# Attention in slots of two heads with a written-out order, and head sums that multiply high and low parts in one matmul

## The edit

A slot is now two heads of one batch, eight slots `s` to a batch pair. One maximum, one reciprocal, one normalisation (GpSimd) and one pair of high and low copies of the transposed probabilities serve both heads; exponentials stay one per head. The bank pairs for scores and for transposes are each one tensor. The order of all work of each engine is written out in `body` instead of coming from the lists per step, and the context tiles `cT_*` have two copies.

The sums are formed per head: the stationary side holds high and low values of the head side by side (64 + 64 columns), the moving side high and low probabilities (112 + 112), over 3 tiles of rows: 6 matmuls a slot, before 9. The low quadrants are added to the high one afterwards: ScalarE copies the low-values quadrant across partitions, VectorE adds and writes the sum into the same bank. The high copy of a piece of an expert weight moves from GpSimd to ScalarE.

```diff
+            def scores(p, last, s):
+                ...
+                wait(pe, exp_ready, 16 * p + 2 * s)
+                for n, (q, k) in enumerate(((q_hi, k_hi), (q_lo, k_hi), (q_hi, k_lo))):
+                    for half in range(2):
+                        rows = slice(64 * half, 64 * half + 64)
+                        mm = pe.matmul(S_BANKS[0:N, half, 0:ME], q[rows, m, i, :], k[i][rows, m, :],
+                                       start=(n == 0), stop=(n == 2))
+                mm.then_inc(scores_made, 1)
+            def turn_probs(p, s):
+                pe.wait_ge(probs_ready, 8 * p + s + 1)
+                wait(pe, pT_ready, 8 * p + s)
+                for e in range(2):
+                    for kt in range(KT):
+                        mm = pe.transpose(PT_BANKS[0:KR, e, kt * N:(kt + 1) * N],
+                                          probs[:, 2 * (s % 2) + e, kt * KR:(kt + 1) * KR], ident[0:N, 0:N])
+                mm.then_inc(pT_made, 1)
-                    wait(pe, o_ready, a)
-                    vh, vl, cols = v_hi[i], v_lo[i], slice(m * 128, (m + 1) * 128)
-                    pt = [t[:, j % 2, :, :, :].rearrange("p t e n -> p t (e n)") for t in (pT_hi, pT_lo)]
-                    product(O_BANK[:, 0:N2],
-                            [(v[:, kt, cols], w[:, kt, :]) for kt in range(KT)
-                             for v, w in ((vh, pt[0]), (vh, pt[1]), (vl, pt[0]))]).then_inc(o_made, 1)
+            def sums(p, s):
+                ...
+                wait(pe, o_ready, 8 * p + s)
+                for e in range(2):
+                    for kt in range(KT):
+                        mm = pe.matmul(O_BANK[:, e * N2:(e + 1) * N2],
+                                       v_both[i][:, kt, 2 * m + e, :, :].rearrange("p l d -> p (l d)"),
+                                       pT[:, s % 2, kt, e, :, :].rearrange("p l n -> p (l n)"),
+                                       start=(kt == 0), stop=(kt == KT - 1))
+                mm.then_inc(o_made, 1)
+            def copy_cross(p, s):                                # ScalarE
+                act.wait_ge(o_made, 8 * p + s + 1)
+                act.activation(o_cross[:], o_parts(O_BANK)[64:128, :, 0, :], ACT.Copy).then_inc(cross_ready, 1)
+            def add_cross(p, s):                                 # VectorE
+                dve.wait_ge(cross_ready, 8 * p + s + 1)
+                dve.tensor_tensor(o_most[:], o_parts(O_BANK)[0:DH, :, 1, :], o_cross[:], ALU.add).then_inc(most_ready, 1)
+            def add_most(p, s):                                  # VectorE
+                dve.wait_ge(most_ready, 8 * p + s + 1)
+                for e in range(2):
+                    mm = dve.tensor_tensor(o_sum[DH * e:DH * e + DH, :], o_parts(O_BANK)[0:DH, e, 0, :],
+                                           o_most[:, e, :], ALU.add)
+                mm.then_inc(sum_ready, 1)
+            def high_of_sums(p, s):                              # ScalarE
+                act.wait_ge(sum_ready, 8 * p + s + 1)
+                act.activation(oT_hi[s // 4][:, s % 4, :], o_sum, ACT.Copy).then_inc(o_hi_ready, 1)
+            def low_of_sums(p, s):                               # VectorE
+                dve.wait_ge(o_hi_ready, 8 * p + s + 1)
+                dve.tensor_tensor(oT_lo[s // 4][:, s % 4, :], o_sum, oT_hi[s // 4][:, s % 4, :].bitcast(F32),
+                                  ALU.subtract).then_inc(o_ready, 1)
+            def maximum(p, s):
+                dve.wait_ge(scores_made, 8 * p + s + 1)
+                dve.tensor_reduce(neg_max[:, 2 * s:2 * s + 2], S_BANKS[0:N, :, 0:M], AX.X, ALU.max,
+                                  negate=True).then_inc(max_ready, 1)
```

An extract of TensorE's written-out order:

```diff
+                turn_probs(p, 2)
+                run(p, last, "c10")
+                scores(p, last, 4)
+                sums(p, 1)
+                run(p, last, "v21")
+                run(p, last, "k31")
+                turn_probs(p, 3)
+                scores(p, last, 5)
+                run(p, last, "xt1")
+                run(p, last, "k20")
+                sums(p, 2)
```

More of the change, by code:

```diff
@@ L37, with names_of, count_of @@
 UNIT_BANKS = 3
[L38 to L52, removed]
-    if last:
[L54 to L62, removed]
+PROLOGUE = ["c00", "c10", "k00", "k10", "k20", "k30", "v00", "xt0", "xt1", "v10", "q0", "c01", "c11"]
+UNITS = ["v20", "k01", "k21", "q1", "k11", "c00", "v01", "v11", "w1", "xt0", "c10", "v21", "k31", "xt1", "k20",
+         "k00", "k10", "k30", "v00", "q0", "w0", "v10", "c01", "c11"]
+NEXT = {"k00", "k10", "k20", "k30", "v00", "v10", "q0", "xt0", "xt1", "c00", "c10", "c01", "c11"}
+def names_of(p, last):
+    if last:
+        return [{"c01": "t0", "c11": "t1"}.get(u, u) for u in UNITS if u not in NEXT or u in ("c01", "c11")]
+    return [u for u in UNITS if u != "w1" or not isinstance(p, int) or p > 0]
+def count_of(p, last, name, kinds):
     def among(names):
@@ L188, in build @@
         first_logits = sb("first_logits", [128, TC * 2 * E])
-        bank = [top.enter_context(nc.psum_tensor(f"bank{i}", [128, 512], F32)) for i in range(8)]
+        banks = [top.enter_context(nc.psum_tensor(f"banks{i}", [128, 2, 512], F32)) for i in range(4)]
+        bank = [banks[i // 2][:, i % 2, :] for i in range(8)]
         weights_in = [None, sem("weights_in1")]
@@ L263, in attention @@
         x_res = [sb(f"x_res{i}", [N, D]) for i in range(2)]
-        S_BANK, PT_BANK, O_BANK, U_BANK = bank[0:2], bank[2:4], bank[4], bank[5:8]
+        S_BANKS, PT_BANKS, O_BANK, U_BANK = banks[0], banks[1], bank[4], bank[5:8]
+        o_sum = O_BANK[:, N:N2]
         x_loaded = sem("x_loaded")
@@ L507, in _ @@
             add_bout(1, 1)
-            def body(p, last):
[L510 to L532, removed]
-                    elif last and s in (10, 12, 14):
-                        split_piece(p, s // 2 - 5)
-                    elif s in (8, 10, 13) and not last and not (isinstance(p, int) and p == 0):
-                        split_piece(p - 1, (8, 10, 13).index(s))
@@ new lines, in run @@
+            def run(p, last, name):
+                if name in names_of(p, last):
+                    split_values(name, batch_in(name), split_count(p, last, name), *v_count(p, last, name))
+            def body(p, last):
+                first = isinstance(p, int) and p == 0
+                normalise(p, 0)
+                if last:
+                    split_piece(p - 1, 0)
+                run(p, last, "v20")
+                if last:
+                    first_rstd_of()
+                if not last:
+                    rstd_of(p + 2)
+                normalise(p, 1)
+                if last:
+                    split_piece(p - 1, 1)
+                    split_piece(p - 1, 2)
+                run(p, last, "v01")
+                normalise(p, 2)
+                run(p, last, "v11")
+                normalise(p, 3)
+                normalise(p, 4)
+                run(p, last, "v21")
+                if not first and not last:
+                    split_piece(p - 1, 0)
+                if not first:
+                    add_bout(0, p + 1)
+                normalise(p, 5)
+                if last:
+                    split_piece(p, 0)
+                    split_piece(p, 1)
+                if not first and not last:
+                    split_piece(p - 1, 1)
+                normalise(p, 6)
+                if last:
+                    split_piece(p, 2)
+                run(p, last, "v00")
+                normalise(p, 7)
+                if not first and not last:
+                    split_piece(p - 1, 2)
+                if not first:
+                    add_bout(1, p + 1)
+                run(p, last, "v10")
@@ L621, in body @@
-            def body(p, last):
-                for s in range(16):
-                    slot(p, last, s, True)
+                unit(n + 1, name, batch_in(name), U_BANK[n % UNIT_BANKS], n_v, (n_v - 1) % 2)
+            def copy_cross(p, s):
[4 more added lines that the diff above has]
+                act.activation(oT_hi[s // 4][:, s % 4, :], o_sum, ACT.Copy).then_inc(o_hi_ready, 1)
@@ new lines, in body @@
+            def body(p, last):
+                first = isinstance(p, int) and p == 0
+                if not first:
+                    high_of_probs(p - 1, 6)
+                run(p, last, "v20")
+                run(p, last, "k01")
+                exponential(p, 0, 0)
+                if not first:
+                    high_of_probs(p - 1, 7)
+                exponential(p, 0, 1)
+                if last:
+                    hi_of_piece(p - 1, 0)
+                if not first:
+                    copy_cross(p - 1, 6)
+                run(p, last, "k21")
+                run(p, last, "q1")
+                if not first:
+                    high_of_sums(p - 1, 6)
+                run(p, last, "k11")
+                exponential(p, 1, 0)
+                if not first:
+                    copy_cross(p - 1, 7)
+                exponential(p, 1, 1)
+                if last:
```

(267 more changed lines are left out.)

379 lines of the change are left out of this document (153 added, 226 removed).

## What the kernel has to compute

```python
def xattn(x, context, Wq, Wk, Wv, Wout, bout):       # 32 batches, 112 rows, 375 context rows
    q = (x @ Wq).reshape(b, n, 8, 64)
    k = (context @ Wk).reshape(b, m, 8, 64)
    v = (context @ Wv).reshape(b, m, 8, 64)
    attn = softmax(einsum('bihd,bjhd->bhij', q, k) * 64 ** -0.5)
    return einsum('bhij,bjhd->bihd', attn, v).reshape(b, n, 512) @ Wout + bout

x = x + xattn(layernorm(x), ctx, Wq, Wk, Wv, Wout, bout)
x = x + moe_ffn(layernorm(x), ...)                   # 8 experts, top 2, and a shared expert
```

## Baseline

| | before |
|---|---|
| time, median of 3 | 1225.27 us (1224.22 to 1228.04) |
| profiled execution: its time, its span | 1226.41 us, 1224.7 us |
| PE busy (share of the span), matmuls | 1154.2 us (94%), 7710 |
| DVE busy, instructions | 747.3 us (61%), 2149 |
| ACT busy, instructions | 671.3 us (55%), 1743 |
| POOL busy, instructions | 761.5 us (62%), 805 |

### Profiler output for the unedited kernel

How to read it: one execution, slowest core, us unless ns; L and a number is a source line. 1 busy time by engine, 2 the same in 40 slices (tenths; PEclk the granted TensorE clock), 3 DMA queues, 4 the chain that set the end, 5 groups by cost and what they waited for, 6 DMA issues and landing times. The chain is left out here.

```text
span 1224.7 us, 27649 instructions
## 1 busy us (share of the span) xinstructions
PE 1154.2 (94%) x7710; PEld 1007.1 (82%) x7710; DVE 747.3 (61%) x2149; ACT 671.3 (55%) x1743; POOL 761.5 (62%) x805
## 2 busy tenths in 40 slices
PE   5989999999999999999999778999899999999997
PEld 4778888888888888888888667888688888888886
DVE  4667777787777777777877735666544333433332
ACT  4667776677676677677767443343133334334332
POOL 4778878977897897789779744556303333333233
PEclk9999999999999999999999888999899999999999
DMA  4213232233213232321322329222328335333761
GB/s 133 85 34 107 60 114 82 84 94 104 90 55 121 75 103 74 112 84 53 125 75 94 114 92 325 88 89 77 105 83 238 57 59 154 58 57 57 219 191 20
DMA packets 103410, 123.78 MB, mean 101 GB/s; under 512 B 19680, under 2 KB 71600, under 8 KB 103344
## 3 DMA queue, kind: packets, MB, share of 16 engines
q1 hardware_dynamic: 82512, 99.00, 25.1%
q0 software_dynamic: 11760, 15.15, 6.9%
q10 hardware_dynamic: 9072, 8.78, 2.5%
HBM read 74.14 MB, written 49.68 MB: 101 GB/s over the span
## 5 line engine op out<-in xcount | busy, mean ns | idle before, releaser
L512 POOL TENSOR_TENSOR probs<-probs,inv_sum 112x375 f32<-112x375 f32 x256 | 208.4, 815 | 91.7 <-DVE inv_sum L741 91.7
L599 ACT ACTIVATE probs<-bank,neg_max 112x375 f32<-112x375 f32 x256 | 147.0, 574 | 124.7 <-DVE neg_max L729 121.5
L1453 DVE TENSOR_TENSOR hT_lo<-bank,hT_hi 128x512 fp32r<-128x512 f32 x91 | 62.9, 691 | 219.3 <-ACT hT_hi L1223 210.5
L1185 POOL DMA_INDIRECT out<-stage,to_row x48 | 74.9, 1561 | 191.2 <-ACT stage L1231 140.6
L729 DVE TENSOR_REDUCE neg_max<-bank 112x1 f32<-112x375 f32 x256 | 127.7, 540 | 32.7 <-PE bank L877 32.3
L756 DVE TENSOR_TENSOR pT_lo<-bank,pT_hi 125x336 fp32r<-125x336 f32 x256 | 129.5, 506 | 28.0 <-ACT pT_hi L614 21.8
L906 PE MATMUL bank<-ident,probs 112*125 112x112 f32 x768 | 138.0, 289 | 7.3 <-POOL probs L512 7.3
L906 PEld LDWEIGHTS bank<-ident,probs 112*125 112x125 f32 x768 | 106.4, 190 | 41.9 <-issue 24.5
L1217 ACT ACTIVATE stage<-bank 128x512 f32<-128x512 f32 x91 | 54.3, 597 | 144.3 <-PE bank L1522 122.8
L478 POOL TENSOR_TENSOR v_lo<-v_raw,v_hi 125x512 fp32r<-125x512 f32 x96 | 123.4, 1285 | 7.5
L614 ACT ACTIVATE pT_hi<-bank 125x336 fp32r<-125x336 f32 x256 | 113.2, 442 | 14.1 <-PE bank L906 14.1
(11 more groups left out here) (267 smaller groups left out, 3337.9 us busy)
## 6 DMA issues: line engine op xcount, KB each, us to landing
w_split_scratch<-stage SPq DMA_DIRECT2D x16, 1536.0 KB, 6.1
ring<-w_split_scratch SPq DMA_DIRECT2D x16, 1536.0 KB
stage<-in_L_ffn_W SPq DMA_DIRECT2D x48, 256.0 KB, 3.2
ctx_in<-in_ctx SPq DMA_DIRECT2D x32, 281.2 KB
xg<-x_sorted_scratch ACTq DMA_DIRECT2D x63, 136.0 KB
x_in<-in_x SPq DMA_DIRECT2D x16, 224.0 KB, 4.0
x_res<-in_x SPq DMA_DIRECT2D x32, 112.0 KB, 3.0
x_scratch<-x SPq DMA_DIRECT2D x32, 112.0 KB, 1.9
```

The source lines that it names most:

```text
L512: pool.tensor_tensor(probs[:, s % 4, :], probs[:, s % 4, :], inv_sum[:, s:s + 1].to_broadcast([N, M]), ALU.mult).then_inc(probs_ready, 1)
L599: act.activation(probs[:, s % 4, :], S_BANK[s % 2][0:N, 0:M], ACT.Exp, bias=neg_max[:, s:s + 1], accum_out=row_sum[:, s:s + 1]).then_inc(e ...
```

## Forecast, written ahead of the run

TensorE was taken to set the pace in the steady attention, busy 233.76 of 240 us. 1225.3 - 42.6 (sums) - 5 (transposes) + 12 (new waits) = 1190 us, range 1170 to 1222.

## Measured

The edit saved 2.8% of the run time.

The changed kernel takes 1193.06 us (median of 9 runs, 1190.86 to 1197.46) against 1227.68 us for the kernel before, timed on the same chips (10 runs): 34.6 us less. The ratio is 0.9719, with a 95% interval of 0.970 to 0.9739. The profiled execution took 1197.39 us, a little over the median, with a span of 1195.7 us; the difference between the two traces is therefore 29.0 us, not 34.6 us.

What follows compares the result with a forecast made beforehand.

Steps and rivals of the forecast that it cites:

- Three matmuls at 0.111 us, 42.6 us: TensorE's sums per two-head slot: 6 matmuls instead of 9, saving 0.33 us per slot, 42.6 us over 128 slots.
- 5 us from transposes of probabilities issued six in a row: TensorE: transposes six in a row instead of three and three save 5 us at changes between kinds of work.
- VectorE has room: VectorE per slot: additions cost 0.6 us more, wide operations return about 0.45; near 4.2 of about 5.0 us, throughput allows the gain.
- 12 us for new waits: Shared score banks, transpose banks not taken in turn, sum bank held through five steps, some 3 us: 12 us charged.

## Looking back

### Why the prediction was right

The prediction was 1190 us, by 42.6 us for three matmuls fewer per slot, 5 us for transposes, and 12 us charged for new waits. The kernel took 1193.06 us. **The main cause of the measured gain is that TensorE, busy 97 to 98% of the steady attention, issues six matmuls per slot of two heads for the weighted sums instead of nine: with three matmuls per slot put back (issued twice, all else unchanged) the kernel took 1230.76 us, 37.7 us more.** The new slots and order are the condition for it: in the old steps the new sums with their additions took 1227.35 us, level with the kernel before. Which part of the new arrangement makes the room, the written-out order itself, the operations of GpSimd and ScalarE on two heads at once, the weight copies moved from GpSimd to ScalarE, or the second copies of the context tiles, was not separated.

Term by term:

- *Three matmuls at 0.111 us, 42.6 us.* Right in kind, 3.4 us too large. In the traces the sums fell from 8.23 to 5.78 us per pair of batches, times 16 pairs 39.2 us, 0.102 us per matmul left out. A matmul keeps its distance whether its stationary side holds 128 columns of high values or 64 high and 64 low ones: six new sums started at 298.72 us and the next work at 299.38, 0.11 us for each.
- *5 us from transposes of probabilities issued six in a row.* Wrong, and small. They take 5.34 us per pair, before 5.40; together with everything else that isn't a sum or idle the time went from 33.24 to 33.40 us per pair. The transposes of context and x took 0.14 us more per pair and the projections 0.07.
- *VectorE has room: 4.2 of 5.0 us per slot, after 0.6 us more for the additions and 0.45 us less by operations on two heads at once.* The total is right: 200.13 of 240 us is 83%, and busy time per slot went from 4.00 to 4.17 us. Both parts were too large. With nine matmuls and no additions in the new slots VectorE was busy 3.68 us per slot, so the new sums cost 0.50 us and the new slots gave back 0.32. The prediction took durations, but neighbouring operations overlap: with maximum, reciprocal and subtraction issued per head again VectorE got only 0.16 us more per slot, and the kernel took 1196.60 us, which its interval doesn't tell from the changed kernel.
- *12 us for new waits on banks shared by two heads and on the sum bank held through five dependent steps.* The place was wrong. In the steady stretch idle time fell, from 1.04 to 0.88 us per pair, and leaving the additions out altogether moved the period by 0.04 us and the time by 4.1 us. The loss lies at the end of the attention: the last pair and what follows it up to the experts take 9.4 us more than before, 71.7 against 62.3 us. Up to the last scores the two kernels are nearly level, 43.9 us before and 44.5 after; behind the last scores it is 18.4 against 27.2 us. The two stretches of the traces, before and after, with the busy time of each engine and the granted clock:

```profile
712.56:730.92 18.36, 13.11 (x73) 11.68 (x74) 6.27 (x20) 4.53 (x16) 5.66 (x7) 0.72 0.27 93
```

```profile
675.72:702.91 27.19, 18.39 (x97) 16.99 (x97) 10.92 (x29) 7.08 (x20) 8.44 (x8) 0.63 0.18 63
```

  Here nothing of a next pair fills TensorE's waits. It is idle 8.8 us against 5.3 (5.3 of these behind the low part of the sums, the last step of the chain on the sum bank, before 1.2), has 97 matmuls instead of 73 left to do, and runs at a lower clock. The additions and their chain, the very waits that were charged for, account for 4.5 of these 8.8 us: without them the same stretch took 22.7 us. The other new wait comes before it: at the start of the last pair TensorE stands still for 9.21 us while VectorE waits 10.89 us and ScalarE 7.51 us, each for a load at the head of its queue that is issued only after the engine has begun to wait. The prediction hadn't read the order of the last pair. All four other kernels timed with the written-out order have the same wait, 7.9 to 8.9 us. What it costs in the end is not shown, since the last pair up to its last scores is only 0.6 us longer than before; neither the statistics nor the weight copies were moved to a later slot. That the forecast came within 3.1 us of the measured time is in part luck: the two savings were put 8.4 us too high together, the 12 us charged for waits in every slot happen to be near the 9.4 us that the end lost, and against the 29.0 us by which the two traces differ the forecast gain of 35.6 us is 6.6 us too high.
- *What the prediction didn't ask* is whether the old order could have turned the saving into time. Only in part. With one of three products left out of the sums and nothing added anywhere, the old steps took 1205.40 us against 1228.59: TensorE shed 2.51 us of sums per pair and the period 1.39 us; most of the rest turned into idle time (2.03 us per pair against 1.04) behind exponentials and normalisations. In the kernel before, ScalarE waited 81.2 us of 480 for maxima; in the changed kernel 11.1 us. The prediction saw in the new slots and order only a source of new waits; they were what let the saving through. But they alone are worth nothing while TensorE is full: with nine matmuls the kernel stays at 1230.76 us, and with the old sums at 1240.35 us (1228.60 to 1241.04).

The waits, longest first, before (first fence) and after (second fence), 120 to 600 us, show the shift (engine, line, what it waited for: total, times, longest):

```profile
ACT probs L599 <- DVE neg_max L729: 81.2, 90, 1.5
POOL probs L512 <- DVE inv_sum L741: 66.7, 58, 2.6
DVE inv_sum L741 <- ACT probs L599: 60.9, 113, 1.2
...
PE bank L877 <- ACT probs L599: 11.4, 11, 1.0
```

```profile
POOL probs L508 <- DVE inv_sum L859: 101.2, 72, 3.3
DVE neg_max L846 <- PE banks L1101: 35.7, 48, 0.9
...
ACT probs L648 <- DVE neg_max L846: 11.1, 24, 0.7
...
PE banks L1127 <- DVE pT L852: 7.5, 12, 0.6
...
DVE inv_sum L859 <- ACT probs L648: 3.4, 11, 0.3
...
PE banks L1115 <- DVE oT_lo L877: 3.0, 12, 0.3
```

Before, the chain from scores over maximum and exponentials to the next scores had waits at every link. After, VectorE and ScalarE mostly wait for TensorE, and the long wait left, GpSimd's 101.2 us, is slack of an engine that isn't the bottleneck.

The Trainium skill, "VectorE: DVE Perf Modes", in the section "The TRN2 errata — SBUF-src ops pay a fixed extra latency per instruction", gives (N + 151) / 0.96 ns for an fp32 tensor_tensor of N elements per partition. That is 391, 507 and 857 ns for 224, 336 and 672 elements. This case's rows have 381, 506 and 849 ns, so it holds within 3% here for the duration of one operation. What merging two neighbours saves is less than the durations say, as the 0.16 us per slot above shows.

### What to carry to other kernels

Work taken from the bottleneck engine becomes time only if the others can run ahead of it. Before pricing such a saving in full, look whether that engine's few waits name a loop of the others: 11.4 us of idle time in 480 looked harmless and hid a second limit, behind which 23.2 of an estimated 42.6 us were all that came in the old steps. And read the written order of the last round on its own, where no next round fills the waits: dependent steps that cost nothing in the steady stretch cost 4.5 us there, and a consumer placed right behind the issue of its load blocks everything in its queue.

### What the runs showed of the hardware

The clock fell with the long wait. In the last pair of the changed kernel TensorE resumes after 9.21 us idle at 646.50 us, at a granted clock of 0.50 until 655 us, and the matmuls of 376 columns then start 0.31 us apart, where in the steady stretch they start 0.17 us apart. The timeline of the changed kernel's TensorE, before the wait and after it:

```profile
299.73 0.34 PE L998 MATMUL banks<-cT_hi,wk_lo 128*128 128x376 f32 x1
299.91 0.33 PE L998 MATMUL banks<-cT_tail,wk_hi 128*128 128x376 f32 x1
300.08 0.34 PE L998 MATMUL banks<-cT_tail,wk_lo 128*128 128x376 f32 x1
...
646.98 0.52 PE L998 MATMUL banks<-cT_lo,wk_hi 128*128 128x376 f32 x1
647.29 0.52 PE L998 MATMUL banks<-cT_hi,wk_lo 128*128 128x376 f32 x1
647.61 0.52 PE L998 MATMUL banks<-cT_tail,wk_hi 128*128 128x376 f32 x1
```

Over 640 to 703 us the granted clock averages 0.70: stretches at 1.2 GHz (0.50 of full speed) between stretches at 2.4 GHz. The Trainium skill, "TensorE: Matmul & The Clock Gate", in the section "HAM oscillation — how this bites in real kernels", describes the same pattern, a clock that drops during waits for data so that the next matmuls start cold; the trace agrees with 0.31 against 0.17 us.

Operations of VectorE that stand next to each other in its queue can overlap, and by how much differs. Two maxima of 0.540 us each took 1.01 us together and two subtractions of the transposed probabilities of 0.498 us took 0.89 to 0.92 us; two additions of 64 by 112, 0.278 us each, took 0.57 us and did not overlap.
